# Graph attention kernel: four octets made from gathered rows of x, and a reordered front

## What was changed

`FILLED` goes from 3 to 4: octet 3 too is gathered as rows of x, which makes eight fills instead of six. Five fills stand behind the last chunk (before: one behind chunk 16, one behind chunk 19, two behind chunk 24), and three behind the preparation of the weights (before two). The first search on VectorE comes after table copy 1 instead of 3. The samples lie in 50 partitions of 25 instead of 125 of 10, and the product that spreads them is made in two parts, the first of which releases the first matmul. `wlin` and `sample_i` share memory with other tiles.

```diff
@@ -44,12 +44,12 @@
 EPS = 1e-5
 
 SAMPLES = 1250
-SAMPLE_TILES = 10
+SAMPLE_TILES = 25
 ROW = 3 * D
 CHUNK = 4
 STAGED = 16
 DIRECT = 4
-FILLED = 3
+FILLED = 4
 DIRECT_BUFFER = (0, 1, 2, 3)
 PERIOD = 16
 
@@ -151,7 +151,7 @@
     BITS = 9
     SHIFTS = 6
 
-    FILL_AFTER = (16, 19, 24, 24)
+    FILL_AFTER = (24, 24, 24, 24, 24)
 
     ITEMS = [item for c in range(CHUNKS)
              for item in [("chunk", c)] + [("fill", f) for f, at in enumerate(FILL_AFTER) if at == c]]
@@ -248,7 +248,7 @@
         eps = sb("eps", [P, 1])
 
         wtab = sb("wtab", [P, ROW])
-        wlin = sb("wlin", [P, D])
+        wlin = h2[:, 0, 0:D]
         ff_diag = sb("ff_diag", [P, P])
         pma_diag = sb("pma_diag", [P, P])
         seed_u = sb("seed_u", [P, 38])
@@ -271,7 +271,6 @@
 
 
         samples = sb("samples", [P, SAMPLES])
-        sample_i = sb("sample_i", [SAMPLE_ROWS, SAMPLE_TILES], I32)
         sample_f = lnv[0:SAMPLE_ROWS, 0, 0:SAMPLE_TILES]
         sample_diag = xp_rows[0:SAMPLE_ROWS, :, :].rearrange("p s n -> p (s n)")[
             :, 24 * D:24 * D + SAMPLES].rearrange("p (k r) -> p k r", k=SAMPLE_TILES)
@@ -283,6 +282,7 @@
         win_first = sb("win_first", [P, DIRECT])
         win_elem = sb("win_elem", [P, DIRECT], I32)
         windows = sb("windows", [P, 4, 2 * WIN + DEG], I32)
+        sample_i = windows[0:SAMPLE_ROWS, 2, 0:SAMPLE_TILES]
         node_i = windows[:, 3, 0:ITS]
         iota_ji = windows[:, 3, ITS:ITS + DEG]
         below = sb("below", [P, 1])
@@ -637,6 +637,7 @@
             pe.wait_ge(pool_cst, POOL_CONSTS)
             pe.transpose(ps[0:D, 3, 0:D], wlin[0:D, :], ident[0:D, 0:D]).then_inc(w_tab_pe, 1)
             pe.transpose(ps[0:D, 3, D:2 * D], wraw[:, D:2 * D], ident[0:D, 0:D]).then_inc(w_tab_pe, 1)
+            pe.wait_ge(samples_sb, 2)
             spread(512, 1024)
             pe.wait_ge(w_tab, 1)
             pe.matmul(ps[0:D, 4, 0:D], wraw[:, 0:D], wlinT, start=True, stop=True).then_inc(w_tab_pe, 1)
@@ -939,11 +940,12 @@
             dve.wait_ge(pool_cst, POOL_CONSTS)
             dve.wait_ge(samples_in, 16)
             link(V.tensor_copy(sample_f[:, :], sample_i[:, :]))
-            V.tensor_tensor(sample_diag[:, :, :],
-                            ident[0:SAMPLE_ROWS, 0:SAMPLE_ROWS].unsqueeze(1).broadcast_to(
-                                (SAMPLE_ROWS, SAMPLE_TILES, SAMPLE_ROWS)),
-                            sample_f[:, :].unsqueeze(2).broadcast_to((SAMPLE_ROWS, SAMPLE_TILES, SAMPLE_ROWS)),
-                            ALU.mult).then_inc(samples_sb, 1)
+            for lo, hi in ((0, 12), (12, SAMPLE_TILES)):
+                V.tensor_tensor(sample_diag[:, lo:hi, :],
+                                ident[0:SAMPLE_ROWS, 0:SAMPLE_ROWS].unsqueeze(1).broadcast_to(
+                                    (SAMPLE_ROWS, hi - lo, SAMPLE_ROWS)),
+                                sample_f[:, lo:hi].unsqueeze(2).broadcast_to((SAMPLE_ROWS, hi - lo, SAMPLE_ROWS)),
+                                ALU.mult).then_inc(samples_sb, 1)
             V.memset(consts[:, :], 0.0)
             V.memset(windows[:, :, 2 * WIN:2 * WIN + DEG], 0)
             for b in range(BITS):
@@ -1109,7 +1111,7 @@
                 table_odd(i)
                 if i < 2:
                     elements_of(i + 1)
-                if i == 3:
+                if i == 1:
                     search(0)
                 if i in (9, 15):
                     u = i // 6
```

## The computation

```python
h = x @ w_lin + b_lin
msg = h[edge_src]
counts = segment_sum(ones, edge_dst); starts = cumsum(counts) - counts
pos = arange(e) - starts[edge_dst]
dense = zeros((n, 32, d)).at[edge_dst, pos].set(msg, mode='drop')
xb = _mab(dense, dense, enc..., mask)           # attention among a node's 32 neighbours
xp = relu(xb @ pma_lin_w + pma_lin_b)
p = _mab(seed, xp, pma..., mask)                # one seed pools the neighbours
out = relu(nan_to_num(_mab(p, p, dec...)))
result = layernorm(x + out)
```

## The kernel as it stood

| | |
|---|---|
| median of 3 runs | 4050.09 us (4048.23 to 4055.37) |
| profiled execution, its own time | 4049.53 us |
| profiled execution, span | 4047.7 us |
| mean granted TensorE clock, share of full speed | 0.916 |
| busy PE, DVE, ACT, POOL (GpSimd) | 77%, 75%, 41%, 74% |
| chain that ended last | POOL 70%, issue 23%, PE 3% |

### Profiler output for the unedited kernel

How to read it: one execution, slowest core, us unless ns; L and a number is a source line. 1 busy time by engine, 2 the same in 40 slices (tenths; PEclk the granted TensorE clock), 3 DMA queues, 4 the chain that set the end, 5 groups by cost and what they waited for, 6 DMA issues and landing times.

```text
span 4047.7 us, 105796 instructions
## 1 busy us (share of the span) xinstructions
PE 3126.2 (77%) x30784; PEld 2002.5 (49%) x30784; DVE 3055.1 (75%) x7166; ACT 1664.2 (41%) x3002; POOL 3000.5 (74%) x3168
## 2 busy tenths in 40 slices
PE   7777777777777777877777777777777877877777
PEld 4545454544454445545455454455444554544444
DVE  6777777777777777777777777777777777777876
ACT  3444444444434434444444444444444444444443
POOL 6777777777777777777777777777777777777772
PEclk8899999899999999999999999899998998999888
DMA  6333333333333333333333333333333333333331
GB/s 213 89 89 88 90 90 88 89 88 90 90 88 89 90 88 89 88 90 89 88 89 90 88 89 87 90 89 88 89 89 88 90 87 90 90 88 89 87 108 35
DMA packets 182788, 368.53 MB, mean 91 GB/s; under 512 B 64029, under 2 KB 116549, under 8 KB 182165
## 3 DMA queue, kind: packets, MB, share of 16 engines
q0 software_dynamic: 152048, 315.92, 29.4%
q1 hardware_dynamic: 29797, 45.03, 3.6%
q10 hardware_dynamic: 320, 0.10, 0.0%
HBM read 348.01 MB, written 16.32 MB: 90 GB/s over the span
## 4 chain that ended last, share of the span: by engine, by line
POOL 70%; issue 23%; PE 3%; DVE 1%; DMA 1%; POOLq 1%; ACT 0%; SPq 0%; DVEq 0%
POOL gathered L615 69%; DMA gathered<-node_table,idx 1%; PE ps L809 1%; POOL windows L572 1%; PE ps L732 1%; PE ps L782 1%; PE ps L683 0%; PE ps L720 0%; POOLq L128 0%; DVE xb L1257 0%; POOLq L130 0%; PE ps L837 0%; DVE windows L1086 0%; DVE gathered L1104 0%; DVE probs_diag L1330 0%
## 5 line engine op out<-in xcount | busy, mean ns | idle before, releaser
L615 POOL DMA_INDIRECT gathered<-node_table,idx x3101 | 2941.2, 948 | 951.1 <-issue 938.5
L720 PE MATMUL ps<-ident,gathered 128*128 128x128 f32 x3128 | 601.7, 323 | 615.6 <-DMA gathered<-node_table,idx 611.4
L720 PEld LDWEIGHTS ps<-ident,gathered 128*128 128x128 f32 x3128 | 497.2, 204 | 966.3 <-issue 807.8
L892 ACT ACTIVATE qT<-ps,cols 128x512 f32<-128x512 f32 x391 | 268.7, 687 | 1080.9 <-PE ps L720 1073.2
L1257 DVE SCALAR_TENSOR_TENSOR xb<-ps,cols,h 128x512 f32<-128x512 f32 x391 | 292.6, 748 | 519.2 <-PE ps L782 518.4
L846 ACT ACTIVATE h_apart<-ps 64x512 f32<-64x512 f32 x782 | 462.2, 591 | 452.8 <-PE ps L720 434.2
L1330 DVE STREAM_TRANSPOSE probs_diag<-probs 32x512 f32<-32x512 f32 x784 | 548.9, 700 | 18.4
L782 PE MATMUL ps<-h,ff_diag 128*128 128x512 f32 x782 | 501.4, 729 | 40.5 <-DVE h L1213 40.4
L732 PE MATMUL ps<-probs_diag,gathered 128*64 128x128 f32 x6256 | 452.3, 288 | 81.6 <-issue 80.2
L732 PEld LDWEIGHTS ps<-probs_diag,gathered 128*64 128x64 f32 x6256 | 365.1, 168 | 250.0 <-issue 232.0
L809 PE MATMUL ps<-xb,pma_diag 128*128 128x512 f32 x782 | 459.6, 670 | 33.6 <-DVE xb L1257 28.9
(11 more groups left out here) (203 smaller groups left out, 3368.0 us busy)
## 6 DMA issues: line engine op xcount, KB each, us to landing
windows<-win_table SPq DMA_DIRECT2D x8960, 2.8 KB
gathered<-node_table,idx POOLq DMA_INDIRECT x3101
node_table<-gathered SPq DMA_DIRECT2D x24, 384.0 KB, 3.1
out_rows<-rows SPq DMA_DIRECT2D x5, 416.0 KB
win_table<-in_dst SPq DMA_DIRECT2D x1, 1716.0 KB
win_table<-in_src SPq DMA_DIRECT2D x1, 1716.0 KB
rows<-in_x SPq DMA_DIRECT2D x2, 640.0 KB, 5.4
rows<-in_x SPq DMA_DIRECT2D x1, 768.0 KB, 7.4
```

The lines of the kernel that those rows point to most:

```text
L615: pool.indirect_dma_start(out=gathered[:, s.slot(0, RING), t * ROW:(t + 1) * ROW], out_offset=None, in_=table, in_offset=bass.IndirectOffs ...
L720: mm = pe.transpose(ps[:, bank, p * P:(p + 1) * P], gathered[:, s.slot(0, RING), lo:lo + 2 * ROW - 2:3], ident[:, :])
L892: nc.scalar.activation(qT[:, s.slot(0, 4), :], ps[:, B_Q, :], ACT.Identity, bias=c_("q_b", P)).then_inc(q_sb, 1)
```

## A guess before measuring

GpSimd's back-to-back gathers were taken to set the end. Starting x gathers near 28.05 us, plus 40.0 us for 32, gives 68.05 instead of 75.62: 7.6 us off, so 4042.5 us, 4039.0 to 4047.0 in 8 of 10 cases.

## Timing with the edit

Change in run time: -0.17%.

The changed kernel takes 4042.99 us (median of 22 runs) against 4049.3 us for the kernel before (22 runs): ratio 0.9983, 95% interval 0.9976 to 0.9990, so 4 to 10 us less. One of the 22 runs of the changed kernel took 4523.78 us at a mean granted TensorE clock of 0.554 of full speed instead of some 0.916; it is a slow run of the chip, and the ratio leaves it out. The execution that was profiled took 4048.41 us, 5.4 above the median; its span is 4046.6 us.

The account below looks back on a forecast made before the run.

Parts of the forecast that it names:

- the gathers of x start at 28.05 us: GpSimd's front: x gathers start near 28.05 instead of 30.04 us, about 1.25 us from the first search, 0.7 from the spread product.
- 32 gathers take 40.0 us: GpSimd: 32 x gathers at 1.25 us each, so octet 4's part of the stream starts at 68.05 instead of 75.62 us.
- the table is stored well before that: Node table's last store: done well before GpSimd goes on at 68.05 us, since two fills leave the chunks ahead of it.
- nothing behind the stream gives it back: After the front: the 7.6 us gain is kept; octet 0 turned near 77 instead of 75.39 us, three gathered octets in reserve.
- The strongest way to the other side: Fills 4 to 7 start the octets 15 us late, octet 12's indices come late, the stream stands still: 4055 us.
- The sum: GpSimd's stream: 75.62 - 68.05 = 7.6 us off, or 6.9 us if the sample product brings nothing.

## Review

### Why the prediction was right

**The main cause.** GpSimd issues one gather after another to the end, 1.25 us each, and the change takes eight of them out of that stream and puts eight others ahead of it, where GpSimd had stood idle for 5.9 us waiting for the table. Of the 7.50 us by which that stream starts earlier in the trace, 5.61 are idle time that is gone (5.91 us before, 0.30 after) and 1.99 the earlier start of the gathers of x. With the fourth octet alone added to the kernel before, the stream moves 5.36 us forward and the time falls by a ratio of 0.9988; with the whole change the stream moves 7.50 us and the ratio is 0.9983 (4049.3 to 4042.99 us). With everything but the fourth octet, the stream moves 0.88 us and the ratio is 0.9999. The stream's move is each time that of one profiled execution.

**Step: the gathers of x start at 28.05 us, 1.25 us from the search's place and 0.7 from the samples.** The trace shows 28.05. The samples gave 0.68 us (the first matmul at 7.95 instead of 8.63 us), the search the rest of 1.99.

**Step: 32 gathers take 40.0 us, so GpSimd goes on at 68.05 instead of 75.62 us.** It went on at 68.12: 7.50 us instead of 7.6.

**Step: the table is stored well before that.** Here the prediction was too sure. It reasoned that two fills leave the chunks ahead of the last store. They do, and the last store is issued 1.8 us earlier (60.65 against 62.40 us), but the stores, which now stand closer, take 4.2 us to land instead of 3.1 (medians):

```profile
60.65 1.12 SPq L512 DMA_DIRECT2D node_table<-gathered  x1
```

```profile
DMA to landing us min/median/max: 3.1/4.2/4.4
```

With the eight gathers of x left out, GpSimd had to wait for the table until 65.87 us. The room was about 2.25 us, enough, but not wide: gathers of x that start 2.3 to 3 us earlier would meet the table again. A fifth octet from x would gain nothing more by this account, an estimate: it takes 10 us out of the stream and puts 10 us ahead of it, where no idle time is left.

**Step: nothing behind the stream gives it back, though the octets start later.** Octet 0 is turned at 78.57 us, 3.2 us later than before and 1.6 later than forecast. With counts added on VectorE that delay the octets by 9.5 us more, the ratio stayed 0.9983. The strongest way to the other side, late indices for octet 12, would have needed some 19 us of delay, by an estimate from the trace: they came at 133.32 us and are wanted near 152. A delay of that size was not run.

**The sum.** 7.6 us off the stream were forecast, and the medians differ by 6.3 (by the ratio 6.9, interval 4 to 10). The front's 7.50 us are read from the traces; the 0.6 to 1.2 us that are missing from them are smaller than what the executions differ by on their own, and were not traced further. The profiled execution of the changed kernel shows how: it is 7.50 us ahead at the start of the stream and only 1.1 us at the end of its span (4046.6 against 4047.7), since each gather took 2 ns longer over some 3,100 gathers, about 5.9 us, and what follows the last gather 0.5 us. Whoever explained that span by contention or by new waits would explain noise: the changed kernel with only the octets' start delayed ran from the same mark to the last gather in 3907.52 us, against 3913.81 here and 3907.95 before.

That the forecast time, 4042.5 us, lies within 0.5 us of the measured 4042.99 is in part luck: the 7.6 us were taken off 4050.09, the median of three runs, and 22 runs gave 4049.3.

### What to carry to other kernels

When one engine issues a uniform stream to the end, price a change by where the stream starts and how many items it still has, and read both at a mark that the two kernels share. Idle time ahead of the stream is worth filling with work taken out of it, but an earlier start of that filler is worth nothing while the stream still waits for another event: here the gathers of x started 1.99 us earlier without the fourth octet, and only the wait grew, while with it the same start came through whole. An event that the stream waits for has its own price: there the stream moved by 0.88 us, which is what the table was stored earlier. And where the gain is a few microseconds, check the pace of the unchanged part in both traces before reading a difference of spans.

### What the runs showed of the hardware

- An indirect gather costs GpSimd the same whether its 128 rows have 256 bytes (x) or 768 bytes (the table): 0.94 to 0.95 us and 0.30 of issue. So exchanging the one for the other changed nothing on this engine here.
- The load of 1250 single samples landed in 50 partitions at 4.37 us in the changed kernel, and in 125 partitions at 4.96 us in the kernel before, though the first has fewer partitions. In the three other traces with 50 partitions it was 4.49 to 4.57 us, and in the other with 125 it was 4.93. By the Trainium skill, "DMA: Bandwidth & Descriptors", section "Why a DMA increments its semaphore by 16 and not by 1", a copy is spread over the largest number of engines up to 16 that divides the outer dimension on both of its sides, which is 10 for 50 partitions and 5 for 125. The trace agrees in direction (0.4 to 0.6 us earlier); how many engines took part was not read.
- That earlier landing brought nothing. VectorE's little cast of the samples took 2.12 us from 4.96 us on before, and 2.71 us from 4.37 on after, and ended both times at 7.08 us, where GpSimd's memset of `h_apart` ended at 7.05 and 7.06. By the Trainium skill, "GPSIMD Engine Reference", section "Specifications", GpSimd shares its SBUF interfaces with VectorE, and they contend when VectorE's instruction is in a 2-port mode or has two SBUF inputs. The trace agrees with a wait of one for the other; in which mode the cast ran was not read, and no run took the memset away. What the first matmul did gain, 0.68 us, came from the product in two parts.
- The same stream of gathers ran at 1.2533 or at 1.2552 us per gather (3917.95 us for 3126 intervals before, 3911.31 for 3116 after), from one execution to the next, which is 6 us in 4050. The difference is spread over the stream: in eight stretches of 430 to 500 us the median busy time of a gather was 946 ns in each before, and 947 or 948 in each after.
